# A transformer feed-forward stage: the low-rank-corrected weights stored as high and low halves instead of as sums

## The edit

The first feed-forward chunk stores the two halves of each folded weight (gate and up: gh and gl; down: dh and dl) instead of the folded sum. The steps from 27 on (HALVES_AT) load the halves straight into the tiles that the matmuls read, and have no cast and no subtraction. Each such load waits until the products of two steps before have read the tile. In the first chunk a tile of halves is split anew only after its store has landed.

```diff
@@ -45,6 +45,7 @@
 S_STEPS = NB * NSH
 UNIT_STEPS = S_STEPS + NB * UNITS_FF
 MIX_AT = (5, 15, 26, 37)
+HALVES_AT = S_STEPS + UNITS_FF
 SIDE_AT = (0, 1, 4, 6, 8, 10, 12, 14, 16, 18)
 STORE_AT = (4, 12, 20)
 OPENING = NT - len(SIDE_AT)
@@ -1348,15 +1349,40 @@
             def load_gate_up(k):
                 w, u, _ = step_place(k)
                 src = dram.moe_gate_up[u] if w < NB else dram.ff_gate_up[u]
-                if w <= NB:
-                    sp.dma_start(raw_g[k % 2].rearrange("p (k n) -> p k n", k=KD), src.rearrange("(k p) n -> p k n", p=P)).then_inc(s.g_in[k % 2], 16)
-                else:
-                    sp.dma_start(raw_g[k % 2], dram.folded_g[u]).then_inc(s.g_in[k % 2], 16)
+                sp.dma_start(raw_g[k % 2].rearrange("p (k n) -> p k n", k=KD), src.rearrange("(k p) n -> p k n", p=P)).then_inc(s.g_in[k % 2], 16)
 
             def load_down(k):
                 w, u, _ = step_place(k)
-                src = dram.moe_down[u] if w < NB else dram.ff_down[u] if w == NB else dram.folded_d[u]
-                sp.dma_start(raw_d[k % 2], src).then_inc(s.d_in[k % 2], 16)
+                sp.dma_start(raw_d[k % 2], dram.moe_down[u] if w < NB else dram.ff_down[u]).then_inc(s.d_in[k % 2], 16)
+
+            def store_gate_up(u):
+                b = (S_STEPS + u) % 2
+                for h, half in enumerate((gh[b], gl[b])):
+                    sp.dma_start(dram.folded_g[h, u], half[:].bitcast(F32)).then_inc(s.g_out[b], 16)
+
+            def store_down(u):
+                b = (S_STEPS + u) % 2
+                for h, half in enumerate((dh[b], dl[b])):
+                    sp.dma_start(dram.folded_d[h, u], half[:].bitcast(F32)).then_inc(s.d_out[b], 16)
+
+            def stored_halves(k, out):
+                u = step_place(k)[1]
+                if k < HALVES_AT + UNITS_FF:
+                    sp.wait_ge(out[(S_STEPS + u) % 2], 32 * (u // 2 + 1))
+                if fold_unit(k - 2) is not None:
+                    sp.wait_ge(out[k % 2], 32 * (fold_unit(k - 2) // 2 + 1))
+
+            def load_gate_up_halves(k):
+                sp.wait_ge(s.up_done, k - 1)
+                stored_halves(k, s.g_out)
+                for h, half in enumerate((gh[k % 2], gl[k % 2])):
+                    sp.dma_start(half[:].bitcast(F32), dram.folded_g[h, step_place(k)[1]]).then_inc(s.gate_up_in[k % 2], 16)
+
+            def load_down_halves(k):
+                sp.wait_ge(s.down_done, (k - 1) * TPB)
+                stored_halves(k, s.d_out)
+                for h, half in enumerate((dh[k % 2], dl[k % 2])):
+                    sp.dma_start(half[:].bitcast(F32), dram.folded_d[h, step_place(k)[1]]).then_inc(s.down_in[k % 2], 16)
 
             def load_lora(u):
                 sp.dma_start(b_raw[u % 2][:], dram.lora_unit[u]).then_inc(s.b_in[u % 2], 16)
@@ -1379,30 +1405,28 @@
             sp.wait_ge(s.split_gl, 1)
             load_gate_up(2)
             for k in range(UNIT_STEPS):
-                if k + 3 < UNIT_STEPS:
+                if k + 3 < HALVES_AT:
                     sp.wait_ge(s.split_gl, k + 2)
-                    if fold_unit(k + 1) is not None:
-                        sp.wait_ge(s.g_out[(k + 1) % 2], 16 * (fold_unit(k + 1) // 2 + 1))
                     load_gate_up(k + 3)
-                if k + 2 < UNIT_STEPS:
+                if k + 2 < HALVES_AT:
                     sp.wait_ge(s.split_dl, k + 1)
-                    if fold_unit(k) is not None:
-                        sp.wait_ge(s.d_out[k % 2], 16 * (fold_unit(k) // 2 + 1))
                     load_down(k + 2)
                 if k in (NSH, 2 * NSH):
                     sp.wait_ge(s.up_done, k)
                     load_xc(k // NSH + 1)
-                if fold_unit(k + 2) is not None:
-                    u = fold_unit(k + 2)
-                    sp.wait_ge(s.taken, uses["fold", u, 1] + 1)
-                    sp.dma_start(dram.folded_g[u], raw_g[k % 2]).then_inc(s.g_out[k % 2], 16)
+                if fold_unit(k + 1) is not None:
+                    sp.wait_ge(s.split_gl, k + 2)
+                    store_gate_up(fold_unit(k + 1))
                 if fold_unit(k + 2) is not None and fold_unit(k + 2) + 2 < UNITS_FF:
                     sp.wait_ge(s.b_l, fold_unit(k + 2) + 1)
                     load_lora(fold_unit(k + 2) + 2)
-                if fold_unit(k + 1) is not None:
-                    u = fold_unit(k + 1)
-                    sp.wait_ge(s.taken, uses["fold", u, 2] + 1)
-                    sp.dma_start(dram.folded_d[u], raw_d[(k + 1) % 2]).then_inc(s.d_out[(k + 1) % 2], 16)
+                if fold_unit(k) is not None:
+                    sp.wait_ge(s.split_dl, k + 1)
+                    store_down(fold_unit(k))
+                if HALVES_AT <= k + 2 < UNIT_STEPS:
+                    load_gate_up_halves(k + 2)
+                if HALVES_AT <= k + 1 < UNIT_STEPS:
+                    load_down_halves(k + 1)
                 if final_chunk(k - 2) is not None:
                     store_rows(final_chunk(k - 2))
             for t in range(TPB):
@@ -1460,6 +1484,8 @@
                     a.wait_ge(s.taken, uses["fold", u, 1] + 1)
                 if k >= 2:
                     a.wait_ge(s.up_done, k - 1)
+                if fold_unit(k - 2) is not None:
+                    a.wait_ge(s.g_out[k % 2], 32 * (fold_unit(k - 2) // 2 + 1))
                 nc.scalar.copy(gh[k % 2][:], raw_g[k % 2]).then_inc(s.split_gh, 1)
 
             def split_down(k):
@@ -1470,6 +1496,8 @@
                     a.wait_ge(s.taken, uses["fold", u, 2] + 1)
                 if k >= 2:
                     a.wait_ge(s.down_done, (k - 1) * TPB)
+                if fold_unit(k - 2) is not None:
+                    a.wait_ge(s.d_out[k % 2], 32 * (fold_unit(k - 2) // 2 + 1))
                 nc.scalar.copy(dh[k % 2][:], raw_d[k % 2]).then_inc(s.split_dh, 1)
 
             def lora_high(u):
@@ -1503,9 +1531,10 @@
                     nc.scalar.copy(m.xc[:, c % 2, 0, :, tile(t)], turned("turn_last", c, t)).then_inc(s.last_h, 1)
 
             def step(k):
-                if k + 1 < UNIT_STEPS:
+                if k + 1 < HALVES_AT:
                     split_gate_up(k + 1)
-                split_down(k)
+                if k < HALVES_AT:
+                    split_down(k)
                 a.wait_ge(s.gate_done, k + 1)
                 if k:
                     a.wait_ge(s.product, k)
@@ -1782,6 +1812,12 @@
                                          m.xc[:, w % 2, 0, j, :], m.xc[:, w % 2, 1, j, :], j == 0, j == KD - 1)
                 return last
 
+            def down_split(k):
+                if k < HALVES_AT:
+                    pe.wait_ge(s.split_dl, k + 1)
+                else:
+                    pe.wait_ge(s.down_in[k % 2], 32 * ((k - HALVES_AT) // 2 + 1))
+
             def down(k, t):
                 w, u, units = step_place(k)
                 if u == 0 and w:
@@ -1793,7 +1829,10 @@
 
             def step(k):
                 w, u, _ = step_place(k)
-                pe.wait_ge(s.split_gl, k + 1)
+                if k < HALVES_AT:
+                    pe.wait_ge(s.split_gl, k + 1)
+                else:
+                    pe.wait_ge(s.gate_up_in[k % 2], 32 * ((k - HALVES_AT) // 2 + 1))
                 if u == 0 and w < NB:
                     pe.wait_ge(s.xc_in[w], 32)
                 if u == 0 and w >= NB:
@@ -1810,7 +1849,7 @@
                 mix_part(k, 1)
                 if k:
                     pe.wait_ge(s.act_l, k)
-                    pe.wait_ge(s.split_dl, k)
+                    down_split(k - 1)
                     down(k - 1, 0)
                     down(k - 1, 1)
                 fold(k, 2)
@@ -1828,7 +1867,7 @@
             for k in range(UNIT_STEPS):
                 step(k)
             pe.wait_ge(s.act_l, UNIT_STEPS)
-            pe.wait_ge(s.split_dl, UNIT_STEPS)
+            down_split(UNIT_STEPS - 1)
             for t in range(TPB):
                 down(UNIT_STEPS - 1, t)
 
@@ -1873,6 +1912,7 @@
 
     def back_phases(self, sem):
         self.b_in, self.g_out, self.d_out = ([sem(f"{n}{b}") for b in range(2)] for n in ("b_in", "g_out", "d_out"))
+        self.gate_up_in, self.down_in = ([sem(f"{n}{b}") for b in range(2)] for n in ("gate_up_in", "down_in"))
         self.split_gh, self.split_gl, self.split_dh, self.split_dl = (sem(n) for n in "split_gh split_gl split_dh split_dl".split())
         self.gate_done, self.up_done, self.silu, self.product, self.act_h, self.act_l = (sem(n) for n in "gate_done up_done silu product act_h act_l".split())
         self.down_done, self.drained, self.taken, self.low_rank, self.b_h, self.b_l = (sem(n) for n in "down_done drained taken low_rank b_h b_l".split())
@@ -1922,8 +1962,8 @@
         self.k_stack = nc.dram_tensor("k_stack", [len(STACK), HKV * DH, NB * T], BF16, kind="Internal").ap()
         self.xn_rows = nc.dram_tensor("xn_rows", [NB * T, D], F32, kind="Internal").ap()
         self.xnT = nc.dram_tensor("xnT", [2, P, NB, KD * T], F32, kind="Internal").ap()
```

(4 more changed lines are left out.)

## What the kernel has to compute

```python
def _matmul_lora(x, w, a, b, scale=1.0):
    out = jnp.einsum('bsd,hd->bsh', x, w)
    return out + jnp.einsum('bsr,hr->bsh', jnp.einsum('bsd,rd->bsr', x, a), b) * scale

gate = _matmul_lora(x, gate_w, gate_a, gate_b)      # 512 -> 1376, rank 16
up = _matmul_lora(x, up_w, up_a, up_b)
hidden = jax.nn.silu(gate) * up
out = _matmul_lora(hidden, down_w, down_a, down_b)  # 1376 -> 512
x = x + _layernorm(out)
```

## The kernel as it stood

| | |
|---|---|
| time, median of 3 runs | 1393.39 us (1393.06 to 1394.26) |
| profiled execution: time, span | 1392.89 us, 1391.2 us |
| TensorE (PE) busy in the span | 1243.8 us, 89% |
| VectorE (DVE), ScalarE (ACT) busy | 829.4 us (60%), 636.7 us (46%) |
| mean granted TensorE clock | 0.958 of full speed |
| HBM read, written | 117.13 MB, 47.19 MB |

### Its profile

One profiled execution on the slowest core, in us unless ns is written; L12 is line 12 of the kernel. 1 busy time (PEld: TensorE's weight loads), 2 busy tenths in 40 slices (PEclk: granted clock), 3 DMA queues, 4 the chain that ended last, 5 costly groups with the idle time before them and its releaser, 6 DMA issues. The chain is left out here.

```text
span 1391.2 us, 19987 instructions
## 1 busy us (share of the span) xinstructions
PE 1243.8 (89%) x7018; PEld 889.7 (64%) x7019; DVE 829.4 (60%) x1636; ACT 636.7 (46%) x1174; POOL 306.1 (22%) x328
## 2 busy tenths in 40 slices
PE   5489999999899897479998899988999999999997
PEld 4345555555453576356665587876887787787886
DVE  5577677777684675512222446477676846846644
ACT  2235556566566443223333235365454653645433
POOL 3213233233222222212221012023012411301100
PEclk9889999999999898599999999999999999999999
DMA  4231311312443044664443555236434423222231
GB/s 168 77 95 44 112 31 52 104 44 68 134 136 103 24 182 182 228 217 145 149 151 124 196 170 189 73 97 200 168 127 139 142 69 107 83 98 77 86 141 38
DMA packets 89554, 165.90 MB, mean 119 GB/s; under 512 B 10672, under 2 KB 51152, under 8 KB 87152
## 3 DMA queue, kind: packets, MB, share of 16 engines
q1 hardware_dynamic: 83136, 143.90, 30.8%
q0 software_dynamic: 6320, 20.71, 5.2%
HBM read 117.13 MB, written 47.19 MB: 118 GB/s over the span
## 5 line engine op out<-in xcount | busy, mean ns | idle before, releaser
L443 DVE TENSOR_REDUCE row_max<-ps_banks 128x1 f32<-128x512 f32 (+3 forms) x352 | 214.3, 637 | 73.5 <-PE ps_banks L599 71.4
L319 ACT ACTIVATE weightsT<-ps_banks 128x512 f32<-128x512 f32 (+1 forms) x352 | 183.0, 563 | 123.1 <-PE ps_banks L617 121.5
L598 PE MATMUL ps_banks<-k_stack,q_stack 96*128 96x256 bf16 (+3 forms) x512 | 140.2, 308 | 19.1 <-DMA k_stack<-k_stack 17.7
L617 PE MATMUL ps_banks<-q_stack,k_stack 98*128 98x256 bf16 (+3 forms) x512 | 129.9, 306 | 12.5 <-DMA q_stack<-maxT 7.8
L248 POOL TENSOR_SCALAR_AFFINE_SELECT weightsT<-weightsT 128x512 f32<-128x512 f32 x128 | 79.9, 636 | 235.6 <-ACT weightsT L319 235.6
L79 PE MATMUL ps_gate<-xc,gate_up_h 128*128 128x512 f32 x240 | 97.2, 405 | 13.5 <-DVE gate_up_l L1565 7.8
L1525 ACT CAST act_h<-act 128x512 fp32r<-128x512 f32 x60 | 37.1, 619 | 150.5 <-DVE act L1681 150.5
L1205 PE MATMUL slot_ps_g<-experts,slot_xT 128*128 x376 | 97.1, 403 | 7.6 <-issue 1.7
L599 PE MATMUL ps_banks<-causal,ident 128*128 128x128 bf16 x512 | 101.1, 223 | 0.0
L1681 DVE TENSOR_TENSOR act<-silu,ps_up 128x512 f32<-128x512 f32 x60 | 40.9, 681 | 98.1 <-issue 65.9
L79 PE MATMUL ps_up<-xc,gate_up_h 128*128 128x512 f32 x240 | 97.1, 405 | 1.7 <-DVE act L1681 1.7
(11 more groups left out here) (247 smaller groups left out, 2633.2 us busy)
## 6 DMA issues: line engine op xcount, KB each, us to landing
slot_y<-slot_y SPq DMA_DIRECT2D x47, 256.0 KB, 2.9
raw_g<-folded_g SPq DMA_DIRECT2D x17, 512.0 KB, 3.2
xc<-xnT SPq DMA_DIRECT2D x8, 1024.0 KB, 8.1
wo_raw<-folded_g SPq DMA_DIRECT2D x16, 512.0 KB, 3.4
experts<-in_experts SPq DMA_DIRECT2D x10, 756.0 KB, 4.5
q_parts<-qkT_parts SPq DMA_DIRECT2D x48, 128.0 KB
q_stack<-q_parts SPq DMA_DIRECT2D x32, 192.0 KB
experts<-in_experts SPq DMA_DIRECT2D x2, 2364.0 KB, 10.8
```

Of the source, the lines that this page charges most:

```text
L319: nc.scalar.activation(weights(n, j)[:, hs[0]:hs[-1] + 1, 0:w], scoreT_bank(n, r)[:, 0:len(hs) * w].rearrange("p (h n) -> p h n", n=w), AC ...
L443: nc.vector.tensor_reduce(row_max[n % 2][:, at:at + (len(hs) - 1) * TPB + 1:TPB], score_bank(n, k)[:, 0:len(hs) * w].rearrange("p (h n) -> ...
L598: nc.tensor.matmul(out[:, o * w:(o + 1) * w], qs[n % BUF][0:KS, h, i * P:(i + 1) * P], ks[n % BUF][0:KS, 0:w], start=True, stop=False)
L617: last = nc.tensor.matmul(scoreT_bank(n, r)[:, o * w:(o + 1) * w], ks[n % BUF][0:KM, j * P:(j + 1) * P], qs[n % BUF][0:KM, h, j * P:T], st ...
```

## Timing with the edit

Faster: a run takes 1.1% less time than it did.

| | before | after |
|---|---|---|
| time, median of 4 runs each | 1393.22 us (1390.68 to 1394.26) | 1376.81 us (1375.25 to 1381.10) |
| ratio | | 0.989, 95% interval 0.9863 to 0.9917 |
| profiled execution: time, span | 1392.89 us, 1391.2 us | 1381.10 us, 1379.3 us |
| TensorE busy | 1243.8 us | 1243.0 us |
| VectorE, ScalarE busy | 829.4, 636.7 us | 766.3, 587.4 us |

The kernel is 16.4 us faster, about twice the 7.7 us that were forecast, and outside the range. TensorE does the same work in the same order.

What follows compares the result with a forecast made beforehand. The prediction took TensorE to bound the kernel where the change acts: 1393.4 us, less 9.2 us of TensorE waits won in two stretches, plus 1.5 us for traffic, gives 1385.7 us; range 1381 to 1392.5 us.

Steps and rivals of the forecast that it cites:

- TensorE bounds this part of the kernel: Where the change acts, TensorE was taken as the limit; from 1285 to 1378 us it never idles.
- steps in which it never idles gain nothing: In most steps of chunks 1 to 3 the dropped casts and subtractions are hidden, their busy time worth nothing.
- TensorE's idle time behind VectorE, in two stretches alike: Between 1060 and 1285 us, 5.4 us of TensorE idle time in each of two stretches can be won.
- 4.6 us a stretch: Gain from TensorE's waits for normalized rows, gate_up_l and a third of smaller ones; 9.2 us over both stretches.
- the 1.2 us of small waits: Rest of a stretch's TensorE idle time, smaller waits behind VectorE; a third of them counted as won.
- one chain: VectorE normalizes four rows (3.88 us), then gate_up_l (2.22 us), down_l (1.69 us), then the rows for the transposes.
- The 1.5 us given back for traffic: Loss in chunks 1 to 3 for pair gathers and row stores that share the DMA engines with the doubled loads.
- DMA share and rate: In a bare step, 91 GB/s at share 0.27 should become about 190 GB/s at 0.55.
- the 10.8 us that were worked out for them: Gate and up halves are asked for 48 matmuls ahead of use; their 1 MB takes some 6 us, in time.
- The strongest way to the other side: Halves queue behind stores and gathers, missing 33 step starts by half a microsecond: 16.5 us lost; slower by over 0.2%: 0.10.
- the doubled stores of the first chunk: Nothing given back for the first chunk, since its doubled stores have two steps to land.

## Afterwards

### Why the prediction was too small by half

The main cause of the outcome: in the 21 steps that also carry norms, pair sums and mixing for the coming chunks, VectorE and ScalarE no longer reached their urgent operations in time for TensorE while they also made the halves of the weights; without the casts and subtractions TensorE runs those 21 steps with no wait, in 200.8 us instead of 217.7 us. With all four operations and all their waits put back on idle tiles, while the halves were still stored and loaded, the kernel took 1393.16 us, 0.9978 of the kernel before (0.9955 to 1.0001), and that stretch 216.05 us.

Point by point:

- The forecast said that TensorE bounds this part of the kernel and that steps in which it never idles gain nothing. Both held. Steps without norms take 8.16 us before and after, and with the operations put back in the last 12 steps alone, those took 89.76 us, as without.
- It looked for the gain in TensorE's idle time behind VectorE, in two stretches alike. That held: 8.5 us were won in steps 27 to 37, 8.4 us in steps 37 to 48. With the subtractions alone put back 7.3 of the 16.9 us returned, with the casts alone 1.7 (one run each).
- The step that failed is the size, "4.6 us a stretch", where 8.5 us were won. It took TensorE's idle time in a stretch, 5.4 us, for the whole loss, and then counted only part of it. Three terms were mis-sized. First, the 1.2 us of small waits were counted at a third, and all of them went: 0.83 us for VectorE's act and 0.44 us for silu, which is ScalarE's and not VectorE's as the forecast had it. Second, idle time is less than lost time: a matmul is shown as 0.39 us long while the next starts 0.23 us after it, so a delay shows only beyond 0.16 us. The wait for silu shows as 0.44 us, but the start came 0.82 us after the last one (1080.17 and 1080.99 us in the lines below) instead of 0.23, which is 0.59 us lost. Four such waits a stretch hide 0.6 us, and delays under 0.16 us are not shown at all; idle and clock taken away from 8.5 us leave about 1.5 us for both, by subtraction. Third, the clock: behind the wait of 2.4 us, TensorE ran at half of 2.4 GHz for seven matmuls, 0.43 us apart instead of 0.23, and for part of the two beside them. In one stretch of the kernel with everything put back the clock did not fall after the same wait, and the step took 11.08 us instead of 12.68: 1.6 us, which the forecast left out, though the mean clock of before was 0.99 and 0.98 in the two stretches and 1.00 behind them.
- The account of how the waits arise was right for one and wrong for the other. The forecast took one chain (four rows normalized, then two subtractions, then the rows for the transposes) as the source of both. That chain, at 1093 to 1102 us, led to the 1.8 us wait for gate_up_l and to the 0.8 us one for act, as the last two of these lines of TensorE before show:

```profile
1080.17 0.39 PE L81 MATMUL ps_down<-down_h,act_l 128*128 128x512 f32 x1
1080.99 0.47 PE L79 MATMUL ps_gate<-xc,gate_up_h 128*128 128x512 f32 x1 [0.44 <-ACT silu L1512]
...
1099.75 0.50 PE L79 MATMUL ps_gate<-xc,gate_up_h 128*128 128x512 f32 x1 [1.75 <-DVE gate_up_l L1565]
...
1104.08 0.50 PE L79 MATMUL ps_up<-xc,gate_up_h 128*128 128x512 f32 x1 [0.83 <-DVE act L1681]
```

  The wait of 2.4 us for the rows stood 55 us later, at 1157 us: there VectorE did nothing for 1.85 us, since the next in its queue was the subtraction, and that waited for a cast that ScalarE reached only behind a table load (1.28 us) and a square root. The remedy is the same, so the sign did not suffer.
- Neither the wait nor the work explains it alone. The waits of VectorE and ScalarE, and the order, with operations of 8 columns cost 0.0 us, the full work without waits 11.3 us, the full work with all waits, TensorE's included, 15.3 us. The last 4.0 us lie in the wait for the rows, which is 2.4 us with the waits and 0.43 us without, once in each stretch: there VectorE stood still behind the cast, and had its two subtractions (1.9 us) still to do before the rows.
- The 1.5 us given back for traffic were not lost. DMA share and rate came as estimated, 0.54 and 189 GB/s in the last window where 0.55 and 190 were forecast. (The loads of a step, of 128x1024 and 128x512 in 4 bytes, come to 0.79 MB before and 1.57 MB after; the forecast has 0.77 and 1.5.) The 512 KB halves of gate and up landed in 3.4 and 4.5 us (medians), well within the 10.8 us that were worked out for them, and no wait of TensorE names a load. The strongest way to the other side (half a microsecond missed in each step) did not happen in any step.
- That the doubled stores of the first chunk cost nothing held: 184.8 us from step 11 to 27 in both.

The terms: 2 x 4.6 less 1.5 is 7.7 us. The stretches were worth 3.9 us more each (0.8 of small waits, 1.5 of hidden delays, 1.6 of clock), and traffic did not take its 1.5 us, which makes the 16.9 us of the trace but for rounding. The medians differ by 16.4 us.

### What to carry to other kernels

Work off the bottleneck engine is not free in steps where its queue also holds something that the bottleneck waits for; sum the queue by step, not over the phase, before calling such work hidden. Size a wait of TensorE by the distance between the starts of its matmuls, compared with an undisturbed step, since the idle column leaves out what the modelled ends cover; and look at the granted clock just behind the longest wait. Trading two engines' work for twice the load traffic cost nothing here: with the DMA share at 0.52 to 0.56, loads with about 11 us to land took 3 to 5 us. Whether a busier DMA would have cost something no run shows.

### What the runs showed of the hardware

The granted clock falls after some waits and not after others of the same length. The 2.4 us wait for the rows occurs four times in the two kernels that have it (before, and everything put back): three times matmuls then start every 0.43 us for a while, once they don't. With the work put back and no waits, the same pair of waits (1.25 and 1.31 us) was followed by half clock in the first stretch and not in the second. These are the two levels that the Trainium skill describes in "TensorE: Matmul & The Clock Gate", part 1: it gives 426.7 ns from start to start for 512 columns at the lower one, and the trace agrees, with 0.43 us. At the upper one it gives 215.7 ns; here the starts are 0.227 us apart, with a new set of weights for every matmul, and the measurement decides.

VectorE's subtraction of 128x1024 takes 1.23 us alone, and 2.3 us where GpSimd adds rows at the same time; the one of 128x512 goes from 0.68 to 1.77 us. Before, at 1094 to 1101 us, on VectorE and then on GpSimd:

```profile
1093.59 3.88 DVE L1623 TENSOR_SCALAR acc<-acc,n_mv,n_rstd 128x512 f32<-128x512 f32 x4
1097.39 2.30 DVE L1565 TENSOR_TENSOR gate_up_l<-raw_g,gate_up_h 128x1024 fp32r<-128x1024 f32 x1
1099.61 1.77 DVE L1569 TENSOR_TENSOR down_l<-wo_raw,down_h 128x512 fp32r<-128x512 f32 x1
```

```profile
1094.22 6.62 POOL L1448 TENSOR_TENSOR x<-x,acc 128x512 f32<-128x512 f32 x4 [7.08 <-DVE acc L1623]
```

The four normalizations in the first line take 3.88 us here and 1.92 us where GpSimd is idle (at 1159 us). The Trainium skill, "GPSIMD Engine Reference", section 1, says that the two engines share their way to SBUF and contend when VectorE reads two SBUF inputs or runs in a 2-port mode; the durations of the subtractions, which read two, agree. The normalizations read one tile, and no run shows in which mode they ran. All this is from operations that coincide; no run here changes what GpSimd does. The slowest subtractions are those right ahead of the 1.8 us wait, so taking them away may have been worth most there.
